# A fused adaLN attention and feed-forward block on eight cores: query and key weights in column halves, SA on TensorE, GA and SB on GpSimd, and another order in the attention units

## The chip, the cores and the metric

The kernel runs on all 8 cores of one Trainium2 chip. Each core computes one of the 8 batch entries, all with the same program and the same weights; nothing passes between cores. The metric is the device time in microseconds of the slowest core.

In the texts and rows, PE is TensorE's matrix product and PEld its weight load, DVE is VectorE, ACT is ScalarE, POOL is GpSimd, and SP issues the DMAs.

## The reference

```python
mod = (_silu(L0_c) @ L0_wmod).reshape(L0_c.shape[0], 6, 1, -1)
sa, ca, ga, sb, cb, gb = (mod[:, i] for i in range(6))
ga = (2 * (ga >= 0) - 1) * jnp.maximum(jnp.abs(ga), 0.25)      # gb likewise
h = _layernorm(x, axis=-1) * (1 + ca) + sa
x = x + ga * attention(h)      # 8 heads of width 64, softmax over 512 keys, then @ Wo + bo
h = _layernorm(x, axis=-1) * (1 + cb) + sb
x = x + gb * ffn(h)            # down(silu(gate(h)) * up(h)), hidden 1408, quantised weights
```

Everything is float32. Per core, x is 512 rows by 512 features. The six modulation vectors come from one vector c (512) and a 512x3072 matrix, 512 columns for each kind: SA, CA, GA, SB, CB, GB.

## The kernel before, in words

Each engine has its own instruction stream, written out by hand; semaphores join them, and an engine executes its stream in the order in which it is written. SP's DMAs go through one queue in written order. So an instruction that waits holds back all that stands behind it on its engine.

**Precision.** Products run in float32r. Each operand is split into a high part (a copy in float32r, `_hi`) and a low part (operand minus high part, `_lo`), and a product is the sum of three: hi·hi, lo·hi and hi·lo. The high part is a copy (`split_hi`, `proj_hi`, `v_his`, `weights_hi`, mostly on ACT), the low part a subtraction (`split_lo`, `proj_lo`, `v_los`, `weights_lo` on DVE; `attended`, `second_lo`, `hidden_lo` on POOL).

**Front.** The rows of x are normalised (ACT, `xn`), transposed by PE (`turn_norm`, line 580) into four banks, and turned into h by scale (1 + CA) and shift SA (`h32`, two quarters on ACT, two on DVE). CA and SA must be columns. The kernel gets a kind's column by scaling its 512x512 weights by silu(c) (per row of the contraction), adding the four 128-row blocks (`first_mod_product` on DVE for SA and CA, line 1050 and 1054; `mod_scaled` and `mod_added` for the later kinds), and summing over partitions with PE against ones (`mod_columns`, line 466, 64 columns wide). Between these steps PE executes transposes of a constant (`keep_warm`, line 575), whose results nobody reads. The numbers of these are `WARM_START` and its neighbours.

**Projections.** Query, key and value weights are loaded in halves of the contraction (`load_w`), and their high parts are made by POOL (query) and ACT (key, value). `project` makes Q and K of a pair of heads, 12 products of 128x128 with 128x512; `values` makes V of 128 rows, 12 products as well. Ahead of the units PE makes Q and K of pairs 0 and 1, the scores of units 0 and 1, the columns of GA, all values, and the row form of GA (`gate_rows`), with which POOL scales the output weights.

**Units.** Attention is done in 8 units u (half of the rows times a pair of heads). For each: `scores` (PE, two tiles of rows, line 489), `row_maxima` (DVE, 1094), `exps` (ACT, four tiles, 817), `row_recips` (DVE, 1099), `divide` (POOL, 1386), `turn` (PE transposes, 503), `weights_hi` and `weights_lo` (ACT 823, DVE 1107), `pv` (PE, 515 and 516), `lower_half` (ACT, 831) and `join_halves` (DVE, 1118), `attended` (POOL, 1398 and 1401). Scores are made one to two units ahead. In units 4 and 5 PE adds the output projections of the first half (`output`, 551); DVE adds them to x (`residual`) and takes moments. In unit 6 the second norm of the first half follows: `second_norm` (POOL, eight small operations, 1475 to 1489), `normalise2` (ACT 863, DVE 1168), `turn_half` (PE, 569), `modulate2` (ACT 871, DVE 1177), `second_hi` and `second_lo` (POOL, 1510). From unit 7 on PE works on the feed-forward part (`up`, 619, and `down`, 638 and 639).

POOL also makes the feed-forward weights float (`zero_point`, 1500), once ACT has looked at them (`look`, 850), and adds the bias to x (`bias_x`).

## Time and profile before

| | |
|---|---|
| time, median of 3 runs | 201.59 us (201.56 to 204.62) |
| the profiled execution's own time | 201.95 us |
| its span (first to last instruction, slowest core) | 200.2 us |
| spans of the cores | 198.7 to 200.2 us |
| PE, PEld | 183.7 (92%), 158.1 (79%) us |
| DVE, ACT, POOL | 122.6 (61%), 111.9 (56%), 109.8 (55%) us |
| DMA | 21.76 MB, mean 109 GB/s |

Some 1.75 us of the profiled execution lie outside its span. Busy shares are over the whole span. A busy PE is not a PE at its peak, as the ends of its matmuls are modelled.

### The profile page before, as it was taken

The numbers are of one execution on the slowest core, as the hardware profiler recorded it, in microseconds if no ns is written. First come the engines' busy times: TensorE is split into PE (matmuls) and PEld (weight loads), VectorE is DVE, ScalarE is ACT, GpSimd is POOL, SyncE is SP. The second block draws the span as 40 slices with busy tenths as digits, with TensorE's granted clock in tenths as the row PEclk, the third lists the DMA queues.
The fourth block names the chain that finished last, engine by engine and source line by source line (L and its number), as shares of the span: only waits on it lengthen the run. The fifth ranks groups of instructions, "written<-read, shape, count | busy, mean of one in ns | idle before, by whom it ended". The sixth has DMA issues, their size and how long they took to land.

```text
span 200.2 us, 3200 instructions; the slowest of 8 cores (198.7 to 200.2 us)
## 1 busy us (share of the span) xinstructions
PE 183.7 (92%) x1184; PEld 158.1 (79%) x1184; DVE 122.6 (61%) x221; ACT 111.9 (56%) x230; POOL 109.8 (55%) x155
## 2 busy tenths in 40 slices
PE   6998899899999979979799589999999999999991
PEld 6988677567887858856578389997999889999880
DVE  0566996935589987884788847625576214444212
ACT  3051769446698598886978857596246202544200
POOL 1021200199756879988676858677795624434220
PEclk9999999999999999999999958999999999999999
DMA  3999999993380008994150500000000011000011
GB/s 65 273 323 243 333 317 329 188 311 147 88 226 3 0 2 210 271 296 108 61 153 7 151 6 5 2 0 0 3 0 0 3 52 52 0 3 0 0 56 59
DMA packets 8562, 21.76 MB, mean 109 GB/s; under 512 B 864, under 2 KB 864, under 8 KB 8544
## 3 DMA queue, kind: packets, MB, share of 16 engines
q1 hardware_dynamic: 8544, 21.52, 37.1%
q8 instruction: 11, 0.18, 0.4%
q14 instruction: 7, 0.06, 0.1%
HBM read 20.47 MB, written 1.05 MB: 107 GB/s over the span
## 4 chain that ended last, share of the span: by engine, by line
PE 56%; DVE 16%; ACT 14%; POOL 6%; DMA 3%; issue 3%; SPq 1%; DVEq 0%; ACTq 0%
PE banks L619 18%; PE banks L450 6%; PE banks L639 5%; PE banks L638 5%; PE banks L533 5%; PE banks L503 4%; ACT square_out L850 4%; ACT pr L817 3%; DMA xr<-x 3%; PE banks L489 3%; PE banks L551 3%; ACT pt_hi L823 2%; DVE wmod_stage L1054 2%; DVE negmax L1094 2%; PE banks L515 2%
## 5 line engine op out<-in xcount | busy, mean ns | idle before, releaser
L1386 POOL TENSOR_SCALAR pr<-pr,rinv 128x512 f32<-128x512 f32 x32 | 24.0, 761 | 12.3 <-DVE rinv L1099 12.3
L619 PE MATMUL banks<-h_lo,w_ff 128*128 128x256 f32 x176 | 28.5, 283 | 0.0
L619 PE MATMUL banks<-h_hi,w_ff 128*128 128x256 f32 x176 | 28.3, 283 | 0.0
L1516 POOL TENSOR_TENSOR g_lo<-g,g_hi 128x256 fp32r<-128x256 f32 x22 | 16.3, 746 | 18.5 <-ACT g_hi L892 18.3
L1107 DVE TENSOR_TENSOR pt_lo<-banks,pt_hi 128x512 fp32r<-128x512 f32 x32 | 21.7, 685 | 7.4 <-ACT pt_hi L823 7.1
L817 ACT ACTIVATE pr<-banks,negmax 128x512 f32<-128x512 f32 x32 | 22.0, 689 | 6.1 <-DVE negmax L1094 6.0
L619 PEld LDWEIGHTS banks<-h_hi,w_ff 128*128 128x128 f32 x176 | 24.4, 192 | 0.2
L619 PEld LDWEIGHTS banks<-h_lo,w_ff 128*128 128x128 f32 x176 | 24.3, 192 | 0.2 <-POOL h_lo L1510 0.2
L1203 DVE SCALAR_TENSOR_TENSOR a_sb<-tanh_sb,banks 128x256 f32<-128x256 f32 x22 | 9.2, 419 | 21.0 <-ACT tanh_sb L886 21.0
L823 ACT ACTIVATE pt_hi<-banks 128x512 fp32r<-128x512 f32 x32 | 19.0, 597 | 4.0 <-PE banks L503 3.7
L503 PE MATMUL banks<-ident,pr 128*128 128x128 f32 x128 | 18.0, 285 | 2.8 <-POOL pr L1386 2.4
L892 ACT ACTIVATE g_hi<-g 128x256 fp32r<-128x256 f32 x22 | 9.1, 416 | 19.7 <-DVE g L1206 19.7
L503 PEld LDWEIGHTS banks<-ident,pr 128*128 128x128 f32 x128 | 14.9, 146 | 6.4 <-issue 5.2
L1094 DVE TENSOR_REDUCE negmax<-banks 128x2 f32<-128x1024 f32 x16 | 19.2, 1213 | 0.8 <-PE banks L489 0.8
L515 PE MATMUL banks<-pt_hi,v_sb 128*128 128x256 f32 x64 | 18.4, 317 | 1.3 <-DVE a L1118 1.2
L886 ACT ACTIVATE tanh_sb<-banks,sg_half 128x256 f32<-128x256 f32 x22 | 10.4, 472 | 13.7 <-PE banks L619 13.4
L639 PE MATMUL banks<-w_ff,g_lo 128*128 128x512 f32 x44 | 17.1, 390 | 0.0
L638 PE MATMUL banks<-w_ff,g_hi 128*128 128x512 f32 x44 | 17.1, 390 | 0.0
L575 PE MATMUL banks<-ident 128*128 128x128 f32 x114 | 15.4, 297 | 1.7 <-POOL ident L1374 1.7
L516 PE MATMUL banks<-pt_lo,v_sb 128*128 128x256 f32 x64 | 16.7, 292 | 0.0
L1500 POOL TENSOR_SCALAR w_ff<-w_raw 128x1536 fp32r<-128x1536 int32 x11 | 16.2, 1481 | 0.0
L850 ACT ACTIVATE square_out<-w_raw 128x1536 bf16<-128x1536 int32 x11 | 16.2, 1472 | 0.0
(139 smaller groups left out, 380.2 us busy)
## 6 DMA issues: line engine op xcount, KB each, us to landing
...
```

The lines of the kernel that those rows point to most:

```text
L503: mm = pe.transpose(TB[n % 2][:, j * HALF + st * P:j * HALF + (st + 1) * P], pr[:, u % 2, 2 * st + w, js], ident[:, :])
L515: pe.matmul(PVB[:, 0:HALF], lhs, pt_hi[:, w, j, :], start=(j == 0), stop=False)
L516: mm = pe.matmul(PVB[:, 0:HALF], lhs, pt_lo[:, w, j, :], start=False, stop=(j == KT - 1))
L619: mm = pe.matmul(bank[:, j * HALF:(j + 1) * HALF], lhs, rhs, start=(n == 0), stop=(n == KT * parts - 1))
L638: pe.matmul(Y[s], g_hi[:, m, cs], w_ff[m][:, 2, :], start=(m == 0), stop=False)
L639: mm = pe.matmul(Y[s], g_lo[:, m, cs], w_ff[m][:, 2, :], start=False, stop=last and not general)
L817: act.activation(pr[:, u % 2, n, :], SC[n], ACT.Exp, bias=negmax[:, u % 2, n:n + 1], scale=1.0, accum_out=ssum[:, u % 2, n:n + 1]).then_in ...
L823: act.activation(pt_hi[:, w, 2 * jj:2 * jj + 2, :], TB[n % 2].rearrange("p (j s) -> p j s", s=HALF), ACT.Copy).then_inc(pt_hi_done, 1)
L850: act.activation(square_out[m >= 2][:, :, :], w_raw[m][:, :, :], ACT.Square, accum_out=squares[:, m:m + 1]).then_inc(looked, 1)
L1094: dve.tensor_reduce(negmax[:, u % 2, 2 * st:2 * st + 2], psum[:, 2 * st:2 * st + 2, :], AXX, ALU.max, negate=True).then_inc(max_done, 1)
L1107: dve.tensor_tensor(pt_lo[:, w, js, :].rearrange(flat), TB[n % 2], pt_hi[:, w, js, :].bitcast(F32).rearrange(flat), ALU.subtract)\
L1386: pool.tensor_scalar(row_, row_, rinv[:, u % 2, n:n + 1], 1.0, ALU.mult, ALU.mult)\
```

## The change

**Weights.** The query and key weights are loaded and split in halves of columns (two pairs of heads each, all rows of the contraction) in place of halves of the contraction. A row piece is 1 KB in place of 2 KB. The DMA queue's order becomes query 0, key 0, value 0 and 1, GA, query 1, key 1, the rest as before. The second halves are needed in unit 0 only.

**SA.** DVE makes no product for SA. PE takes the raw weights of SA as its stationary operand and silu(c) as a moving operand of one column, 16 products ahead of the first norm transposes.

**GA and SB.** GA is scaled by POOL in place of ACT and added by POOL in place of DVE, between the two halves of the query weights and ahead of the gate. SB is added by POOL in place of DVE, in unit 0 between the two divisions.

**Front order.** The high part of h follows each quarter on ACT. Values 0 are made ahead of the first scores, and GA's columns between the two score tiles. There are 56, 1, 6 and 13 filling transposes in place of 84, 2, 8 and 16. PVB and TB[1] change places in the front's banks.

**Units 1 to 6.** PE's order is the same. On ACT, `exps` of tiles 2 and 3 move; on DVE, `row_maxima` and `row_recips`; on POOL, `attended` and `zero_point`.

```diff
-WARM_START, WARM_ROWS, WARM_SCALE, WARM_NORM = 84, 2, 8, 16
+WARM_START, WARM_ROWS, WARM_SCALE, WARM_NORM = 56, 1, 6, 13
...
+        def part_of(w, i):
+
+
+            if w < 2:
+                return slice(0, KT), slice(i * F // 2, (i + 1) * F // 2)
+            return slice(i * KT // 2, (i + 1) * KT // 2), slice(0, F)
...
             sp.wait_ge(mod_row_loaded[SA][2], 16)
-            load_w(0)
-            load_w(1)
+            load_half(0, 0)
+            load_half(1, 0)
+            load_half(2, 0)
+            load_half(2, 1)
             load_wmod(GA)
-            load_w(2)
+            load_half(0, 1)
+            load_half(1, 1)
             sp.dma_start(bv_h[:, :], b_v).then_inc(bv_loaded, 16)
-            load_w(3)
+            load_half(3, 0)
+            load_half(3, 1)
             load_wmod(GB)
...
+            def mod_from_rows(kind, bank):
+
+                pe.wait_ge(silu_step, 3)
+                for k in range(KT):
+                    pe.wait_ge(mod_row_loaded[kind][k], 16)
+                    for f in range(KT):
+                        mm = pe.matmul(bank[:, f:f + 1], wmod_st[kind][:, k, f * P:(f + 1) * P],
+                                       c_silu[:, k:k + 1], start=(k == 0 and f == 0),
+                                       stop=(k == KT - 1 and f == KT - 1))
                 mm.then_inc(mod_mm, 1)
...
             keep_warm(WARM_START)
+            mod_from_rows(SA, SC[0])
             for t in range(ST):
                 turn_norm(t)
                 if t < ST - 1:
                     keep_warm(WARM_ROWS)
-            mod_columns(SA, SC[0], 0)
             keep_warm(WARM_SCALE)
             mod_columns(CA, SC[1], 0)
             keep_warm(WARM_NORM)
 
 
-            for part in (0, 1):
-                project(0, 0, (part,))
-                project(1, 0, (part,))
+            for ks in ((0, 1), (2, 3)):
+                project(0, 0, (0,), ks)
+                project(1, 0, (0,), ks)
+            project(0, 0, (1,))
+            project(1, 0, (1,))
+            project(0, 1, (0,))
+            project(1, 1, (0,))
             projection(0, 0, 0, (2,))
             projection(1, 0, 0, (2,))
-            projection(0, 1, 0, (0, 2, 1))
-            projection(1, 1, 0)
+            project(0, 1, (2,))
+            project(1, 1, (2,))
+            projection(0, 1, 0, (1,))
+            projection(1, 1, 0, (1,))
+            values(0)
             scores(0, 0)
+            mod_columns(GA, PJ, 0)
             scores(0, 1)
-            mod_columns(GA, PJ, 0)
-            values(0)
             values(1)
...
-            for f in (0, 2):
                 act.wait_ge(h32_even_done, f // 2 + 1)
                 act.activation(hT_hi[:, f, :], h32[:, f, :], ACT.Copy).then_inc(h_hi_even, 1)
             split_hi(1, 0)
-            split_hi(1, 1)
+            split_hi(2, 0)
+            split_hi(2, 1)
             act.wait_ge(bq_ready, 1)
             proj_hi(0, 0)
             proj_hi(1, 0)
-            mod_scaled(GA)
             proj_hi(0, 1)
-            split_hi(2, 0)
-            split_hi(2, 1)
             proj_hi(1, 1)
+            v_his(0)
+            split_hi(1, 1)
             exps(0, range(4))
-            v_his(0)
             v_his(1)
...
-                elif u < 6:
+                elif u == 5:
                     exps(u + 1, (2,))
                 if u == 0:
                     mod_scaled(SB)
                     proj_hi(2, 0)
                     proj_hi(2, 1)
+                if u == 6:
+                    normalise2(0)
                 if u:
                     lower_half(u - 1, 1)
                 if u == 1:
+                    exps(2, (2, 3))
                     proj_hi(3, 1)
-                if u in (2, 3):
+                if u == 2:
+                    exps(3, (2,))
+                if u == 3:
+                    exps(4, (2, 3))
+                weights_hi(u, 1, 0)
+                if u in (0, 4):
                     exps(u + 1, (2,))
-                weights_hi(u, 1, 0)
-                if u < 2:
-                    exps(u + 1, (2,))
-                elif u < 6:
+                if u in (2, 5):
                     exps(u + 1, (3,))
                 weights_hi(u, 1, 1)
-                if u < 2:
+                if u in (0, 4):
                     exps(u + 1, (3,))
                 if u == 0:
                     proj_hi(3, 0)
                 if u == 6:
-                    normalise2(0)
+                    modulate2(0)
                     exps(7, (2, 3))
-                    modulate2(0)
+                    second_hi(0)
...
-            first_mod_product(SA)
...
             split_lo(0, 0)
-            split_lo(0, 1)
             for f in range(KT):
                 wait_h_hi(dve, f)
                 dve.tensor_tensor(hT_lo[:, f, :], h32[:, f, :], hT_hi[:, f, :].bitcast(F32), ALU.subtract)\
                     .then_inc(h_lo_done, 1)
             split_lo(1, 0)
-            split_lo(1, 1)
+            split_lo(2, 0)
+            split_lo(2, 1)
             proj_lo(0, 0)
             proj_lo(1, 0)
+            split_lo(0, 1)
             proj_lo(0, 1)
-            mod_added(GA)
-            split_lo(2, 0)
             proj_lo(1, 1)
+            v_los(0)
             row_maxima(0, 0)
+            take_columns(GA)
             row_maxima(0, 1)
-            take_columns(GA)
-            split_lo(2, 1)
             row_recips(0, 0)
             row_recips(0, 1)
-            v_los(0)
             v_los(1)
+            split_lo(1, 1)
             row_maxima(1, 0)
...
-                if u == 0:
-                    mod_added(SB)
...
+                for pair in (2 * i, 2 * i + 1):
+                    ns = slice(pair * P, (pair + 1) * P)
+                    pool.tensor_scalar(W_hi[0][:, :, ns], w_st[0][:, :, ns], QSCALE, 1.0, ALU.mult, ALU.mult)\
+                        .then_inc(w_hi_done[0], 1)
+                if i == 0:
+                    pool.wait_ge(silu_step, 3)
+                    mod_scaled(GA)
+            mod_added(GA)
             gate_columns(0, GA)
             diagonal(0)
             divide(0, 0)
...
                 if u == 6:
+                    attended(4)
                     second_norm(0)
                 divide(u + 1, 0)
-                if 0 < u < 5:
+                if u == 0:
+                    mod_added(SB)
+                if u == 6:
+                    zero_point(4)
```

PE's front before, from the last norm transposes (line 580) to the key projections. The stage 0 weights are SA's, stage 1 CA's:

```order
L580 MATMUL banks<-ident_49,xn_104 128x128 x4
L466 MATMUL banks<-ones_50,wmod_stage0_105 128x64 x4
L575 MATMUL banks<-ident_49 128x128 x8
L466 MATMUL banks<-ones_50,wmod_stage1_106 128x64 x4
L575 MATMUL banks<-ident_49 128x128 x16
L450 MATMUL banks<-hT_hi_97,Wq_hi_91 128x512 x8
L450 MATMUL banks<-hT_hi_97,Wq_lo_92 128x512 x8
L450 MATMUL banks<-hT_lo_98,Wq_hi_91 128x512 x8
L450 MATMUL banks<-hT_hi_97,Wk_hi_93 128x512 x4
L450 MATMUL banks<-hT_lo_98,Wk_hi_93 128x512 x4
L450 MATMUL banks<-hT_hi_97,Wk_lo_94 128x512 x4
```

and after, the start, and then the same place as above:

```order
L598 MATMUL banks<-ident_49 128x128 x56
L487 MATMUL banks<-c_silu_55,wmod_stage0_105 128x1 x16
L603 MATMUL banks<-ident_49,xn_104 128x128 x4
...
L598 MATMUL banks<-ident_49 128x128 x6
L478 MATMUL banks<-ones_50,wmod_stage1_106 128x64 x4
L598 MATMUL banks<-ident_49 128x128 x13
L462 MATMUL banks<-hT_hi_97,Wq_hi_91 128x512 x8
L462 MATMUL banks<-hT_hi_97,Wq_lo_92 128x512 x8
L462 MATMUL banks<-hT_hi_97,Wk_hi_93 128x512 x8
L462 MATMUL banks<-hT_lo_98,Wq_hi_91 128x512 x8
L462 MATMUL banks<-hT_lo_98,Wk_hi_93 128x512 x8
L462 MATMUL banks<-hT_hi_97,Wk_lo_94 128x512 x8
```

SA's sum has moved ahead of the norm transposes and is 16 products one column wide; the key's high product has moved ahead of the products with h's low part.

POOL before, from the query weights to the gate's diagonal:

```order
L1529 TENSOR_SCALAR Wq_hi_91<-w_stage0_99 128x1024 x2
L1439 TENSOR_SCALAR gate_sign_60<-modc_59 128x4
...
L1466 TENSOR_SCALAR gate_diag_79<-ident_49,gate_col_62 128x128 x4
L1386 TENSOR_SCALAR pr_82<-pr_82,rinv_71 128x512 x4
L1424 TENSOR_TENSOR w_stage3_102<-w_stage3_102,gate_a_77 128x512 x4
L1432 TENSOR_SCALAR Wo_hi_89<-w_stage3_102 128x1024 x2
```

and after, from the query weights to the gate's first step (stage 2 is GA's):

```order
L1557 TENSOR_SCALAR Wq_hi_91<-w_stage0_99 128x4x128 x2
L1443 TENSOR_SCALAR wmod_stage2_107<-wmod_stage2_107,c_silu_55 128x512 x4
L1557 TENSOR_SCALAR Wq_hi_91<-w_stage0_99 128x4x128 x2
L1435 TENSOR_TENSOR wmod_stage2_107<-wmod_stage2_107 128x1024
L1437 TENSOR_TENSOR wmod_stage2_107<-wmod_stage2_107 128x512
L1466 TENSOR_SCALAR gate_sign_60<-modc_59 128x4
```

Four scalings and two additions now stand between POOL's query weights and the gate.

ACT before, in unit 6: `pt_hi` is `weights_hi`, `pr` is `exps`, `c` is `lower_half`, line 863 `normalise2`, 871 `modulate2`, 878 `second_hi`:

```order
L823 ACTIVATE pt_hi<-banks 128x512 [waits ring_ready]
L817 ACTIVATE pr,ssum<-banks,negmax 128x512
L823 ACTIVATE pt_hi<-banks 128x512 [waits ring_ready]
L831 ACTIVATE c_85<-banks 64x256 [waits joined,pv_ready]
L823 ACTIVATE pt_hi<-banks 128x512 [waits ring_ready] x2
L863 ACTIVATE xn_0_136<-xr,shift,rstd 128x512 [waits shift2_done]
L817 ACTIVATE pr,ssum<-banks,negmax 128x512 [waits max_done]
L817 ACTIVATE pr,ssum<-banks,negmax 128x512
L871 ACTIVATE h_32_0_144<-banks,modc 128x256 [waits norm2_turned]
L871 ACTIVATE h_32_0_144<-banks,modc 128x256
L831 ACTIVATE c_85<-banks 64x256 [waits joined,pv_ready]
L878 ACTIVATE h_hi_140<-h_32_0_144 128x256 [waits h2_32_first] x2
```

and after, with 892, 900 and 907 for these three:

```order
L852 ACTIVATE pt_hi<-banks 128x512 [waits ring_ready]
L846 ACTIVATE pr,ssum<-banks,negmax 128x512
L852 ACTIVATE pt_hi<-banks 128x512 [waits ring_ready]
L892 ACTIVATE xn_0_136<-xr,shift,rstd 128x512 [waits shift2_done]
L860 ACTIVATE c_85<-banks 64x256 [waits joined,pv_ready]
L852 ACTIVATE pt_hi<-banks 128x512 [waits ring_ready] x2
L900 ACTIVATE h_32_0_144<-banks,modc 128x256 [waits norm2_turned]
L900 ACTIVATE h_32_0_144<-banks,modc 128x256
L846 ACTIVATE pr,ssum<-banks,negmax 128x512 [waits max_done]
L846 ACTIVATE pr,ssum<-banks,negmax 128x512
L907 ACTIVATE h_hi_140<-h_32_0_144 128x256 [waits h2_32_first] x2
L860 ACTIVATE c_85<-banks 64x256 [waits joined,pv_ready]
```

`normalise2` has moved ahead of `lower_half` of unit 5, the last two exponentials behind `modulate2`, and `lower_half` of unit 6 behind `second_hi`. On DVE the row maxima of unit 7's second tile stand behind `normalise2` now, and the reciprocals behind `modulate2`. On POOL `attended(4)` stands ahead of `second_norm(0)` at unit 6's start, and `zero_point(4)` between the two divisions for unit 7.

## Rows read from the trace of the kernel before

**Rows 1.** Spans and granted clock by core, two of the eight.
```profile
core 5: 200.2 us, clock 0.983
...
core 6: 198.9 us, clock 1.000
```

**Rows 2.** Busy time by stretch: PE, PEld, DVE, ACT, POOL, clock, DMA share.
```profile
84.00:98.00 14.00, 11.71 (x85) 9.24 (x84) 9.13 (x17) 11.47 (x28) 11.88 (x23) 1.00 0.60 188
...
112.00:128.00 16.00, 12.86 (x84) 12.21 (x83) 11.35 (x23) 10.94 (x23) 11.96 (x22) 0.79 0.15 46
```

**Rows 3.** Timeline, 12 to 36: start, length, engine, line, operation.
```profile
12.27 0.49 DVE L1050 TENSOR_SCALAR wmod_stage<-wmod_stage,c_silu 128x512 f32<-128x512 f32 x1
...
15.84 2.46 DVE L1054 SCALAR_TENSOR_TENSOR wmod_stage<-wmod_stage,c_silu 128x512 f32<-128x512 f32 x3
...
18.36 1.10 PE L466 MATMUL banks<-ones,wmod_stage 128*128 128x64 f32 x8 [0.62 <-DVE wmod_stage L1054]
...
21.88 2.17 PE L450 MATMUL banks<-hT_hi,Wq_hi 128*128 128x512 f32 x8 [0.66 <-ACT hT_hi L909]
...
33.86 1.66 PE L489 MATMUL banks<-qk 64*128 64x512 f32 x12
```

**Rows 4.** Line 344: the eight DMAs of SA's and CA's rows, issue and landing.
```profile
L344 SPq DMA_DIRECT2D wmod_stage<-wmod x8: 429/479/758, 3.0 to 6.9; - x8
...
DMA to landing us min/median/max: 6.9/7.7/9.0
```

**Rows 5.** Line 348: its first DMA, GA's weights, issue and landing.
```profile
L348 SPq DMA_DIRECT2D wmod_stage<-wmod x1: 1267/1267/1267, 14.0 to 14.0; - x1
...
DMA to landing us min/median/max: 13.7/13.7/13.7
```

**Rows 6.** Chain that ended last: the value products ahead of unit 0.
```profile
46.12 5.67 PE banks L533 x24
```

**Rows 7.** Waits of PE: in total, times, longest.
```profile
PE banks L569 <- DVE xn L1168: 2.7, 1, 2.7
...
PE banks L503 <- POOL pr L1386: 2.4, 3, 1.0
...
PE banks L515 <- DVE a L1118: 1.2, 2, 1.0
...
PE banks L533 <- DVE Wv_lo L1075: 0.9, 1, 0.9
```

**Rows 8.** Timeline of POOL, 54 to 68.
```profile
55.05 2.68 POOL L1386 TENSOR_SCALAR pr<-pr,rinv 128x512 f32<-128x512 f32 x2 [1.14 <-DVE rinv L1099]
...
63.94 4.09 POOL L1416 TENSOR_SCALAR wmod_stage<-wmod_stage,c_silu 128x512 f32<-128x512 f32 x4
```

**Rows 9.** Groups by line and shape, 0 to 142: busy, mean ns.
```profile
L817 ACT ACTIVATE pr<-banks,negmax 128x512 f32<-128x512 f32 x32 | 22.0, 689 | 6.1 <-DVE negmax L1094 6.0
...
L1408 POOL TENSOR_TENSOR wmod_stage<-wmod_stage 128x1024 f32<-128x1024 f32 x1 | 2.4, 2386 | 0.0
```

**Rows 10.** Line 1386, POOL's division: min, median, max ns.
```profile
L1386 POOL TENSOR_SCALAR pr<-pr,rinv x32: 683/692/1587, 42.9 to 117.3; 128x512 f32<-128x512 f32 x32
```

**Rows 11.** Timeline of unit 6, 110 to 124.
```profile
110.08 0.25 DVE L1161 BATCH_NORM_AGGREGATE mv<-stats 128x2 f32<-128x6 f32 x2
...
111.48 0.19 POOL L1475 TENSOR_SCALAR veps<-mv 128x2 f32<-128x2 f32 x1
...
113.94 0.19 POOL L1489 TENSOR_SCALAR shift<-newt 128x2 f32<-128x2 f32 x1
...
115.33 0.54 DVE L1168 TENSOR_SCALAR xn<-xr,mv,rstd 128x512 f32<-128x512 f32 x1
...
116.02 1.94 PE L569 MATMUL banks<-ident,xn 128*128 128x128 f32 x8 [2.68 <-DVE xn L1168]
...
116.64 1.36 POOL L1386 TENSOR_SCALAR pr<-pr,rinv 128x512 f32<-128x512 f32 x2 [1.16 <-DVE rinv L1099]
...
120.47 2.92 POOL L1510 TENSOR_TENSOR h_lo<-h,h_hi 128x256 fp32r<-128x256 f32 x4 [1.29 <-ACT h_hi L878]
```

78 lines of the change are left out of this document (38 added, 40 removed).

## The prediction

> **What bounds the kernel now.** I read the cores first, then the busy time by stretch, then PE's waits, then the timeline around the long ones. The slowest core spans 200.2 us at a mean clock of 0.983, a core at full clock 198.9 [rows 1]. So part of the span is clock. PE is the path: it is busy 92% of the span, and its long waits all lie ahead of the feed-forward part. They are 2.7 us for DVE's normalised rows, 2.4 in three waits for POOL's divided weights, 1.2 for DVE's joined halves and 0.9 for the low part of the value weights [rows 7]. Two stretches hold most of the idle time: in 84 to 98 PE is busy 11.71 of 14 us while POOL is busy 11.88 of them, and in 112 to 128 it is busy 12.86 of 16 at a clock of 0.79 [rows 2]. That clock is an average of the two levels: 0.21 x 16 / 0.5 = 6.7 us ran at 1.2 GHz in place of 2.4. The wait of 2.68 us at 113 to 116 stands right before it [rows 11].
>
> Ahead of all this lies a chain that PE only fills with transposes: DVE's products for SA and CA from 12.27 to 18.30, PE's column sums at 18.36, h, the first projection at 21.88 [rows 3].
>
> The profiled execution took 201.95 us, 1.75 over its span and 0.36 over the median of 201.59. I sum against 201.95 and take off 0.36 at the end.
>
> **Term A, the front.** DVE's SA products go. They took half of 12.27 to 18.30, but CA cannot simply move up by 3.0 us: the eight row DMAs are issued from 3.0 to 6.9 and take longer one after the other, 6.9 to 9.0, so SA's first land at 9.9 and CA's last at 15.9 [rows 4]. The last of three additions (2.46 / 3 = 0.82) then ends at 16.7. PE is no earlier: eight records of the nearest kind take 1.10 [rows 3], so the 16 products for SA, 32 records, take some 4 us, from 9.9 to 14. Behind them stand 19 transposes and six more of filling. Eight transposes took 1.94 at 1.2 GHz [rows 11], 0.12 each at the full clock, so 3.0 in all: 17.0. CA's columns start there in place of 18.36: 1.4 us gained, less than half of the apparent sum, and with no slack on either side.
>
> The 48 products of the first projections filled 21.88 to 33.86 [rows 3], 11.98 us. A row of 24 products takes 5.67, 0.236 each [rows 6], so 48 take 11.3. The new order drops most of the waits, as the key's high product covers the low parts: 0.7 gained. The value weights now land ahead of GA, and the 0.9 us wait for their low part goes [rows 7]. That is 1.4 + 0.7 + 0.9 = 3.0 gained.
>
> GA gives part of it back. It is issued at 14.0 and lands at 27.7 [rows 5]. The order of the queue changes, but as many bytes stand before GA, so I leave 27.7. POOL then scales it, 4 x 0.69 [rows 10], and ends at 30.5. It makes the second half of the query weights, as large as two divisions, 1.4, is at 31.9, and adds: 2.39 [rows 9] and half of it, 3.6 in all. GA's product is ready at 35.5. PE comes to it after projections (ending 33.86 - 2.1 = 31.8), 12 value products (2.8) and half of the 12 score products (0.8): 35.4. So with POOL undisturbed, the wait is 0.1.
>
> POOL isn't undisturbed. Two divisions took 2.68 in place of 1.38, and four scalings 4.09 in place of 2.77, both while DVE was adding wide tiles [rows 8, 10]: 1.3 us more each time. The two additions here meet DVE's low part of the second query half, which is released at the same moment. I take 0.8 for it, between 0 (no meeting) and 2.6 (two such losses, and PE waits for both). The gate's chain behind GA's columns loses cover too: 24 value products (5.67) stood there, now 12 and six score products (2.8 + 0.8), 2.1 less. I take 0.6 of it, between 0 and 2.1. Term A is -3.0 + 0.1 + 0.8 + 0.6 = -1.5, between -2.9 and +1.8.
>
> The Trainium skill ("SBUF — State Buffer", section Who interferes with whom) says that a DVE instruction with two SBUF inputs and a GpSimd instruction that reads SBUF share one port pair, and whichever starts first holds it to its end. The long POOL rows agree. By that rule both engines' work for GA would be laid end to end, a rival below.
>
> **1 KB pieces.** No row has them. The bound from below is 0; from above I take 10% on the 1 MB that stands before the value weights, 0.3 us by the landing rates here. Nothing on the path waits for it: the first projection waits for h. I take 0.
>
> **Term B, units 0 to 5.** PE's order is the same, so only waits can go: 2.4 for POOL and 1.2 for DVE, 3.6 at most [rows 7]. In unit 1 the sum of SB leaves DVE and two exponentials move up, so the division for unit 2 comes earlier; in unit 4 the joined half no longer stands behind the row maxima, which ends a wait of 1.0 [rows 7]. But POOL has to carry 3.6 us more (SB's addition), and GA's scaling and addition before, and it was busy 85% of 84 to 98, 2.1 us short of full [rows 2]. It divides, makes a_hi and a_lo for the output products, and converts weights there, whatever the order. I take the one wait that doesn't hang on POOL, -0.9, between 0 (POOL's sum sets the pace) and -2.1 (its idle time all used).
>
> **Term C, units 6 and 7.** Here the order costs. Before: moments ready at 110.33, `second_norm` starts at 111.48 and ends at 114.13, DVE's rows at 115.33 to 115.87, PE turns them at 116.02; the division for unit 7's second tile starts at 116.64, POOL's h_lo at 120.47 [rows 11]. After: `attended(4)` moves up, so the shift is ready 1.15 us earlier. On ACT, though, `normalise2` stands ahead of `lower_half`, so ACT waits for the shift, then normalises, and only then comes `lower_half`; behind it, in turn, are DVE's join, ACT's and DVE's weights and DVE's own `normalise2`. The 1.15 are used up: PE turns at the old moment.
>
> Behind that turn, the exponentials of tiles 2 and 3 now wait for the maxima (behind `normalise2` on DVE) and for `modulate2` on ACT. Counted from PE's turn: half of the turn (0.5 at the full clock), two `modulate2`, two exponentials at 0.69 [rows 9], then the reciprocals behind DVE's `modulate2`. With 0.55 a piece for `modulate2` (less than an exponential) and an allowance of 0.4 for the reciprocals and the handovers, that is 0.5 + 1.1 + 1.4 + 0.4 = 3.4 us, against 0.6 before. The division thus starts 2.8 later, ends after 1.4, `attended(5)` takes 1.2 (before, from 118.00 to 119.18, where POOL's idle time of 1.29 ahead of 120.47 begins), and h_lo starts at 3.4 + 1.4 + 1.2 = 6.0 after the turn, against 4.45. PE meanwhile does one `pv` and stands before unit 7's transposes, which need the division. The first `up` needs h_lo. So 1.6 us are lost, at whatever clock. It is between -1.0 (the shift's gain kept) and +3 (the clock stays low over both waits; the low 6.7 us cost 1.3 between the two cores of [rows 1]).
>
> **Sum.** -1.5 - 0.9 + 1.6 = -0.8, so 201.15 for a profiled execution, **200.8 us** as a median.
>
> **Rivals.**
>
> *Unit 6 costs nothing* (27%). The waiting `normalise2` and the late division are hidden, as POOL and ACT come to them earlier than I think. For it: PE waited 2.68 us there anyway. Against: three moved steps all lengthen the same chain. Then -1.5 - 0.9 = -2.4: 199.2; with the clock held as on the core of 198.9 as well, 1.3 less, 197.9.
>
> *The clock falls in the front* (13%), the slower side. From 10 to 14 PE now executes products of one column, with a gap before them, where full transposes stood. The one fall in the trace came after PE had idled 2.68 us [rows 11], and 6.7 us ran at 1.2 GHz. Whether such thin products hold the clock no row shows. If it falls for that long while PE makes SA, the norm transposes and CA's columns, its work in these takes up to 6.7 / 2 = 3.4 more, and all of it is on the path: -0.8 + 3.4 = +2.6, or 204.2. It decides from 0.8 on: with more than that lost in the front, the kernel is slower than before.
>
> *POOL and DVE laid end to end* (15%). The additions of GA and SB both meet DVE's two-input subtractions: 2.6 in place of 0.8 in the front, and 0.7 more in unit 0, where the division waits behind SB. -0.8 + 2.5 = +1.7: 203.3.
>
> *The change doesn't free CA's sum* (inside term A, not a case of its own): if CA's rows land 0.5 later or the thin products take longer than their nearest kind, 1 us of the 1.4 is left: 201.2.
>
> **Chances.** Forecast 45%, the three rivals 27, 13 and 15. The range takes the forecast, most of each rival, and leaves out the clock-held corner and the pile-up of two slow ones: 197.6 to 204.4. Two per cent, 4.0 us, is about what a measurement of this kernel can tell from no change: faster needs less than 197.6, which only the first rival in its best form reaches with more of term B, 12%; slower needs over 205.6, two slow rivals at once, 5%; within 83%.
>
> **What the profile after would show.** Right: CA's columns at about 17.0 and the first projection 1.5 to 2 us earlier; GA's additions on POOL as the last thing that PE waits for ahead of unit 0, near 35.5 to 37; unit 4's `pv` without a wait for the joined half; in unit 6, PE's turn after a wait of 2.5 to 3 us and then a second wait of about 2 us, for POOL's division, with the clock low. Wrong: a clock below 1.00 in 10 to 20; no second wait in unit 6; a POOL idle for over 2 us in units 3 and 4, which would mean that term B is larger. It would also be wrong if SP's queue brings GA later than 28.

## The result, and the profile after

| | before | after |
|---|---|---|
| time, median | 201.88 us (201.56 to 204.62, 4 runs) | 207.43 us (206.14 to 207.76, 4 runs) |
| ratio | | 1.0265, 95% interval 1.0242 to 1.0288 |
| the profiled execution | 201.95 us, span 200.2 | 207.76 us, span 205.7 |

The change is slower, by 5.5 us, and the time lies outside the range given (197.6 to 204.4). In some executions, whatever the kernel, one die or core is several per cent longer than the rest at a lower clock: the medians and ratios of the experiments leave such executions out, and of the one trace among them (c1, whose core 6 took 210.1 us) core 1 is read.

The cores of the profiled execution, which answer to [rows 1]:

```profile
core 0: 205.7 us, clock 0.954
core 1: 201.5 us, clock 0.983
...
core 6: 204.0 us, clock 0.966
```

Before, the cores lay within 1.5 us; now six lie at 201.4 to 203.0 and two above. So there are two questions: what costs a common core 2 us, and what costs the slowest another 4. Busy time by stretch, first of core 0, then of core 1 (us, busy time of PE, PEld, DVE, ACT and POOL, granted clock, DMA share, GB/s):

```profile
10.00:20.00 10.00, 9.96 (x62) 9.98 (x61) 3.46 (x9) 2.94 (x4) 1.97 (x3) 0.66 1.00 311
...
36.00:48.00 12.00, 10.42 (x39) 7.07 (x37) 4.50 (x8) 4.98 (x11) 8.46 (x15) 0.72 0.80 256
```

```profile
10.00:20.00 10.00, 10.00 (x79) 10.00 (x78) 3.78 (x10) 3.52 (x6) 2.27 (x3) 0.83 0.96 304
...
36.00:48.00 12.00, 10.42 (x55) 7.23 (x52) 7.54 (x10) 7.62 (x16) 10.03 (x17) 1.00 0.80 258
```

Between 10 and 20 us the clock falls on every core, to the lower level (1.2 GHz in place of 2.4): 0.34 x 10 / 0.5 = 6.8 us of it on core 0, 0.17 x 10 / 0.5 = 3.4 on core 1. Before, it was 1.00 there on all eight. PE is busy in all 10.00 us of it on core 1: busy time alone does not show that the clock will hold. Core 0 falls a second time after 36: 0.28 x 12 / 0.5 = 6.7 us. Core 6 does too, for 3.4.

The front of core 1, timeline of PE and POOL, with one instruction of DVE:

```profile
10.36 3.80 PE L487 MATMUL banks<-c_silu,wmod_stage 128*128 128x1 f32 x32
...
18.27 1.00 PE L478 MATMUL banks<-ones,wmod_stage 128*128 128x64 f32 x8
...
21.18 2.53 PE L462 MATMUL banks<-hT_hi,Wq_hi 128*128 128x512 f32 x8 [0.47 <-ACT hT_hi L937]
...
27.67 3.98 POOL L1443 TENSOR_SCALAR wmod_stage<-wmod_stage,c_silu 128x512 f32<-128x512 f32 x4 [8.05 <-DMA wmod_stage<-wmod]
...
31.74 1.32 POOL L1557 TENSOR_SCALAR Wq_hi<-w_stage 128x512 fp32r<-128x512 f32 x2
...
33.09 1.23 DVE L1103 SCALAR_TENSOR_TENSOR Wq_lo<-w_stage,Wq_hi 128x1024 fp32r<-128x1024 f32 x1 [2.42 <-POOL Wq_hi L1557]
...
33.14 3.44 POOL L1435 TENSOR_TENSOR wmod_stage<-wmod_stage 128x1024 f32<-128x1024 f32 x1
...
36.66 1.27 POOL L1437 TENSOR_TENSOR wmod_stage<-wmod_stage 128x512 f32<-128x512 f32 x1
...
37.98 1.10 PE L478 MATMUL banks<-ones,wmod_stage 128*128 128x64 f32 x8 [1.58 <-POOL wmod_stage L1437]
```

CA's columns (L478) stand at 18.27. The 18.36 of [rows 3] is core 5's; the median of the cores was 17.88 before and is 18.71 now, so they come later and not earlier. GA's product is ready at 37.93, and PE waits 1.58 for it. All eight cores wait for it, for 1.3 to 1.6 us; on cores 0 and 6 alone the clock falls behind it. On core 0 the same wait ends at 39.40, and the products behind it run at half clock, 2.07 in place of 1.21 us for four:

```profile
39.40 1.50 PE L478 MATMUL banks<-ones,wmod_stage 128*128 128x64 f32 x8 [1.58 <-POOL wmod_stage L1437]
...
42.40 2.07 PE L556 MATMUL banks<-Wv_hi,hT_hi 128*128 128x512 f32 x4
```

PE's waits on core 1 (total, times, longest), against [rows 7]:

```profile
PE banks L592 <- DVE xn L1195: 2.9, 1, 2.9
PE banks L526 <- POOL pr L1413: 1.9, 2, 1.0
...
PE banks L478 <- POOL wmod_stage L1437: 1.6, 1, 1.6
PE banks L574 <- POOL a_lo L1428: 1.5, 1, 1.5
...
PE banks L538 <- DVE a L1145: 0.7, 1, 0.7
```

The totals mix places. Of POOL's 1.9, 0.96 is unit 7's, so in units 0 to 5 the waits for its divisions went from 2.4 to 0.9; in unit 4 one of 0.84 for DVE's pt_lo stands in place of one for the division. The 0.7 for the joined half is unit 2's, where it was 0.24. Unit 4's own wait for the join, 0.96 before, is gone, but PE waits there a little later for POOL's a_lo, with which it starts the output product. Timeline of PE before (core 5), and of PE and POOL after (core 1):

```profile
97.09 0.39 PE L515 MATMUL banks<-pt_hi,v_sb 128*128 128x256 f32 x1 [0.96 <-DVE a L1118]
```

```profile
95.20 0.37 PE L538 MATMUL banks<-pt_hi,v_sb 128*128 128x256 f32 x1
...
97.16 0.73 POOL L1428 TENSOR_TENSOR a_lo<-a,a_hi 128x256 fp32r<-128x256 f32 x1
...
97.95 0.50 PE L574 MATMUL banks<-Wo_hi,a_hi 128*128 128x512 f32 x1 [1.55 <-POOL a_lo L1428]
```

Unit 6 of core 1, against [rows 11]:

```profile
112.44 0.19 POOL L1516 TENSOR_SCALAR shift<-newt 128x2 f32<-128x2 f32 x1
...
112.66 0.81 ACT L892 ACTIVATE xn<-xr,shift,rstd 128x512 f32<-128x512 f32 x1 [1.20 <-POOL shift L1516]
113.50 0.38 ACT L860 ACTIVATE c<-banks 64x256 f32<-64x256 f32 x1
...
115.14 0.55 DVE L1195 TENSOR_SCALAR xn<-xr,mv,rstd 128x512 f32<-128x512 f32 x1
...
115.84 1.73 PE L592 MATMUL banks<-ident,xn 128*128 128x128 f32 x8 [2.94 <-DVE xn L1195]
...
119.41 1.36 POOL L1413 TENSOR_SCALAR pr<-pr,rinv 128x512 f32<-128x512 f32 x2 [3.99 <-DVE rinv L1126]
...
120.24 1.06 PE L526 MATMUL banks<-ident,pr 128*128 128x128 f32 x8 [0.96 <-POOL pr L1413]
...
121.94 2.79 POOL L1537 TENSOR_TENSOR h_lo<-h,h_hi 128x256 fp32r<-128x256 f32 x4
```

ACT waits 1.20 us for the shift, `lower_half` comes behind it, and PE turns the rows 4.63 us after unit 6's second tile (111.21), where it was 4.36 (111.66 to 116.02). The division then starts 3.57 after the turn (before 0.62), and h_lo 6.10 after it (before 4.45).

**Where the 5.5 us are.** The slowest core before (5) against the slowest after (0), by the starts of PE's instructions:

| stretch | before | after | difference | forecast |
|---|---|---|---|---|
| to the first projection | 21.88 | 22.59 | +0.7 | -1.4 |
| its 48 products | 11.98 | 11.44 | -0.5 | -0.7 |
| from there to unit 0's transposes | 17.77 | 21.38 | +3.6 | +0.6 |
| unit 0's to unit 6's transposes | 56.79 | 57.02 | +0.2 | -0.9 |
| unit 6's second tile to `down` | 42.92 | 44.46 | +1.5 | +1.6 |

The third row holds the wait for GA (+1.6), the wait for the value weights that went (-0.9) and the second fall (core 1 took 13.00 us from GA's columns to unit 0, core 0 16.01: +3.0).

That is the slowest core's loss. A common core's 2 us are another sum: by the medians of the eight cores, unit 0's transposes start at 51.37 before and 51.20 after, so the front's losses and gains cancel, and the stretch from unit 6's second tile to `down` takes 42.44 before and 44.69 after. So unit 6 costs the common core its 2 us, and the second fall and the longer first one cost the slowest another 4.

### The profile page after: what moved, and what is told of

The parts are those of the page before. It is cut to its first block, busy times and chain, and to the rows that moved or that the text cites. A ratio compares the mean times of both kernels' runs of the same rounds, so it can differ in the third digit from the quotient of the medians.

```text
span 205.7 us, 3173 instructions; the slowest of 8 cores (201.4 to 205.7 us)
## 1 busy us (share of the span) xinstructions
PE 186.7 (91%) x1172; PEld 161.3 (78%) x1172; DVE 116.9 (57%) x213; ACT 109.9 (53%) x226; POOL 122.7 (60%) x165
## 3 DMA queue, kind: packets, MB, share of 16 engines
HBM read 20.47 MB, written 1.05 MB: 105 GB/s over the span
## 4 chain that ended last, share of the span: by engine, by line
PE 42%; POOL 17%; DVE 11%; ACT 11%; DMA 11%; issue 4%; SPq 2%; POOLq 0%; ACTq 0%; DVEq 0%
PE banks L642 17%; DMA wmod_stage<-wmod 11%; PE banks L556 5%; PE banks L662 5%; PE banks L661 5%; POOL pr L1413 3%; ACT square_out L879 3%; PE banks L574 3%; ACT pr L846 3%; DVE pt_lo L1134 3%; POOL wmod_stage L1443 2%; PE banks L512 2%; DVE negmax L1121 2%; POOL w_ff L1527 2%; ACT pt_hi L852 2%
## 5 line engine op out<-in xcount | busy, mean ns | idle before, releaser
L642 PE MATMUL banks<-h_hi,w_ff 128*128 128x256 f32 x176 | 28.8, 286 | 0.0
L642 PEld LDWEIGHTS banks<-h_hi,w_ff 128*128 128x128 f32 x176 | 24.9, 195 | 0.2
L526 PE MATMUL banks<-ident,pr 128*128 128x128 f32 x128 | 17.3, 277 | 4.4 <-POOL pr L1413 3.9
L526 PEld LDWEIGHTS banks<-ident,pr 128*128 128x128 f32 x128 | 14.1, 141 | 8.1 <-issue 5.5
L921 ACT ACTIVATE g_hi<-g 128x256 fp32r<-128x256 f32 x22 | 9.2, 418 | 19.7 <-DVE g L1233 19.7
L879 ACT ACTIVATE square_out<-w_raw 128x1536 bf16<-128x1536 int32 x11 | 16.2, 1475 | 0.0
L1527 POOL TENSOR_SCALAR w_ff<-w_raw 128x1536 fp32r<-128x1536 int32 x11 | 16.2, 1475 | 0.0
L512 PE MATMUL banks<-qk 64*128 64x512 f32 x96 | 15.6, 437 | 0.4 <-ACT pr L846 0.3
```

The lines of the kernel that those rows point to most:

```text
L512: mm = pe.matmul(SC[2 * st + w], qk[rows, pair, q_part, cols_], qk[rows, pair, k_part, :], start=(q_part == Q_HI and k_part == K_HI), stop ...
L526: mm = pe.transpose(TB[n % 2][:, j * HALF + st * P:j * HALF + (st + 1) * P], pr[:, u % 2, 2 * st + w, js], ident[:, :])
L642: mm = pe.matmul(bank[:, j * HALF:(j + 1) * HALF], lhs, rhs, start=(n == 0), stop=(n == KT * parts - 1))
L879: act.activation(square_out[m >= 2][:, :, :], w_raw[m][:, :, :], ACT.Square, accum_out=squares[:, m:m + 1]).then_inc(looked, 1)
L1527: pool.tensor_scalar(w_ff[m][:, :, :], w_raw[m][:, :, :], -ZERO_POINT, 1.0, ALU.add, ALU.mult)\
```

## The experiments

Kernels of one set ran on one chip, each against the kernel before on that chip.

| set | kernel | median us | ratio | 95% interval |
|---|---|---|---|---|
| 1 | e1 SA as before | 204.25 | 1.008 | 1.0047 to 1.0113 |
| 1 | e2 SA 64 columns | 205.03 | 1.0136 | 1.0067 to 1.0205 |
| 1 | e3 GA as before | 206.96 | 1.0202 | 1.013 to 1.0275 |
| 1 | e4 unit 6 as before | 203.76 | 1.0039 | 1.0015 to 1.0064 |
| 2 | c1 changed again | 205.93 | 1.0113 | 1.0086 to 1.0141 |
| 2 | e5 before, SA one column | 205.18 | 1.008 | 1.0058 to 1.0102 |
| 2 | e6 three mended | 202.39 | 0.9947 | 0.9921 to 0.9973 |
| 3 | e7 mended, SB on DVE | 200.70 | 0.994 | 0.9914 to 0.9966 |
| 3 | e8 mended, SA one column | 202.12 | 1.0018 | 0.9989 to 1.0047 |
| 3 | e9 mended, GA on GpSimd | 202.53 | 1.0038 | 1.0015 to 1.0061 |
| 3 | e10 changed, GA's wait filled | 204.95 | 1.0126 | 1.0083 to 1.017 |
| 4 | c3 changed, third time | 207.76 | 1.0278 | 1.022 to 1.0336 |
| 4 | e12 GA's wait filled | 205.06 | 1.0158 | 1.0093 to 1.0223 |
| 4 | e13 mended, other orders | 198.88 | 0.9867 | 0.9781 to 0.9953 |
| 4 | e14 mended, unit 6 as changed | 205.28 | 1.011 | 1.0017 to 1.0202 |
| 5 | e15 the kernel of e13 again | 198.36 | 0.9838 | 0.9817 to 0.9859 |

The kernel before took 202.75, 203.46, 201.84, 202.13 and 201.91 us (medians of sets 1 to 5). Sets 2 and 4 ran on one chip.

### SA's operand of one column

e1, SA undone:

```diff
-            mod_from_rows(SA, SC[0])
+            mod_columns(SA, SC[0], 0)
+            first_mod_product(SA)
```

> The changed kernel with SA alone as before: DVE's products, the 64 columns wide sum behind the norm transposes, 84, 2, 8 and 16 fillers. Theory clock (the one-column products make the clock fall, and the slowest core loses 3 to 4 us by it): no fall between 10 and 20 us on any core, the first projection at 21.5 to 22, and the time falls from 207.4 to 203 to 204. Theory GA (the loss is GpSimd's late product for GA, with the wait and the clock fall at 40 us behind it): the fall in the front goes too, but cores with a fall at 40 us stay, and the time is 206 or more. Theory unit 6 (the front loses nothing net): 207, as CA's sum comes 1 us later again.

No core fell between 10 and 20; the first projection came at 19.9 to 20.8, earlier than the 21.5 to 22 expected. Two cores fell at 39 to 40, and the time, 204.3, lies between the theories. But both theories took the 207.4 of another chip as their base. Set 1 ran with the clock of 0.81 of a section below, and with that the changed kernel itself stands at 1.0113 (c1), against 1.0080 here, with overlapping intervals. So e1 shows that the fall goes with SA's change, and not what it costs.

e2, the same products with a wide moving operand:

```diff
-                    mm = pe.matmul(bank[:, f:f + 1], wmod_st[kind][:, k, f * P:(f + 1) * P],
-                                   c_silu[:, k:k + 1], start=(k == 0 and f == 0),
+                    mm = pe.matmul(bank[:, f * 64:(f + 1) * 64], wmod_st[kind][:, k, f * P:(f + 1) * P],
+                                   c_silu[:, k:k + 1].to_broadcast([P, 64]), start=(k == 0 and f == 0),
```

> The changed kernel, with silu(c) repeated to 64 columns as the moving operand of SA's 16 products; weights, order and place are the same. If it is the single column that lets the clock fall (theory columns), no core falls between 10 and 20 us, the 16 products take 2.2 to 4.4 us and the time is 203 to 204. If the clock falls because of the place (a gap before the products, waits for the rows of the weights), it falls at 11.6 to 14.6 us as in the changed kernel and the time is 207.

Timeline of core 0, and its stretch 10 to 20:

```profile
10.53 3.68 PE L487 MATMUL banks<-c_silu,wmod_stage 128*128 128x64 f32 x32
...
17.10 1.10 PE L478 MATMUL banks<-ones,wmod_stage 128*128 128x64 f32 x8 [0.16 <-DVE wmod_stage L1084]
```

```profile
10.00:20.00 10.00, 9.47 (x85) 8.99 (x83) 4.83 (x12) 4.56 (x8) 1.52 (x3) 1.00 0.98 294
```

It is the single column: 64 columns take no longer (3.68 against 3.80 us), no core falls, and CA's columns stand at 16.2 to 17.3, where the forecast had 17.0. The place and the weights were the same. The time missed its 203 to 204 and is no better than c1's: PE now reached GA earlier, waited up to 1.84 us for it, and two cores fell at 38 to 40 us, behind that wait.

e5 puts the one column into the kernel before (with 56, 1, 6 and 13 fillers), e8 into the mended kernel (e6, below).

```diff
             keep_warm(WARM_START)
+            mod_from_rows(SA, SC[0])
...
-            mod_columns(SA, SC[0], 0)
...
-            first_mod_product(SA)
```

> The kernel before with SA's sum alone changed: one-column products ahead of the norm transposes, 56, 1, 6 and 13 fillers, no DVE product for SA. Theory clock: all cores fall at 11 to 15 us, CA's sum at 18.2 to 19.7 and the first projection at 21.2 to 22.6 as in the changed kernel, so nothing is gained and up to 1 us lost: ratio 1.000 to 1.006. With GA on ACT and DVE PE does not wait for it, so there is no fall at 40 us. If instead the one-column products alone carry the loss, the ratio is 1.015 or more.

> The mended kernel with SA's moving operand back at one column. Theory clock: all cores fall to 0.5 at 11 to 15 us, CA's sum from 16.7 to 18.2 or 19.6, and the slowest core loses 1.5 to 2.5: ratio 1.001 to 1.007 (0.995 with the wide operand). If the one column costs nothing by itself, 0.995.

e5: all cores fell, CA's columns came at 18.2 to 19.6, and it is 0.8% slower, a little over the theory's range. e8: all fell, 1.0018 against 0.994 (e7) on the same chip, so 0.8% again (e8 keeps SB on GpSimd, which between e6 and e7 moved the ratio by 0.001). This pair is what prices the fall. Stretch 10 to 20 of core 1, first of e8, then of e7:

```profile
10.00:20.00 10.00, 10.00 (x63) 10.00 (x63) 3.46 (x9) 2.93 (x4) 1.57 (x3) 0.66 0.99 303
```

```profile
10.00:20.00 10.00, 9.21 (x82) 8.73 (x80) 4.91 (x12) 4.66 (x8) 1.50 (x3) 1.00 1.00 311
```

### GA on GpSimd, and the second fall

e3 undid GA's part in the changed kernel:

```diff
             proj_hi(1, 0)
+            mod_scaled(GA)
             proj_hi(0, 1)
...
-            split_lo(0, 1)
+            mod_added(GA)
             proj_lo(0, 1)
...
-                if i == 0:
-                    pool.wait_ge(silu_step, 3)
-                    mod_scaled(GA)
-            mod_added(GA)
```

> The changed kernel with GA scaled by ACT and added by DVE, as before; the second query half's low part behind values 1. Theory clock (front): the first fall stays on all cores, PE's wait for GA's columns of about 1.6 us and the second fall at 40 us on cores 0 and 6 go; the slowest core gains about 3, 204.0 to 204.5. Theory GA (the GA product is the main loss): 202.5 to 203.5. If POOL's later work in units 0 and 1 (GA's 8 us of POOL) is what costs, unit 1 also starts 1 us earlier.

1.0202, worse than expected and not conclusive: seven cores fell for 6.8 us in the front, and PE, at a granted clock of 0.81 from 29 to 46 us, came late to GA and didn't wait for it at all.

e9 is the mended kernel with GA's part as changed, that is, with the edit above taken back.

> The mended kernel with GA scaled and added by GpSimd, as changed (one-column SA and unit 6 stay mended). The front reaches the first scores at 34.3 to 35.5, and GpSimd has GA's product at 36.5 to 37.5. Theory GA: PE waits 1 to 2 us ahead of GA's columns, some cores fall to 0.5 at 38 to 40 us and the ratio is 1.000 to 1.005. If ACT and DVE are no quicker with GA: 0.995.

1.0038 against 0.994: 1.0%, as expected. All eight cores waited for GA, 1.5 to 2.0 us, and two of them fell. Timeline of core 1, where PE waits 1.61 us (1 to 2 expected) and runs at half clock behind it, and its stretch 36 to 48:

```profile
36.28 1.10 PE L478 MATMUL banks<-ones,wmod_stage 128*128 128x64 f32 x8 [1.61 <-POOL wmod_stage L1436]
...
38.80 2.07 PE L556 MATMUL banks<-Wv_hi,hT_hi 128*128 128x512 f32 x4
```

```profile
36.00:48.00 12.00, 11.72 (x52) 8.44 (x53) 5.97 (x9) 6.54 (x14) 9.05 (x17) 0.86 0.70 207
```

e10 and e12 are the changed kernel with the wait filled; c3 is the changed kernel beside e12.

```diff
             scores(0, 0)
+            keep_warm(12, SC[2])
             mod_columns(GA, PJ, 0)
```

> The changed kernel, with 12 filling transposes (1.4 us at full clock) between the first scores and GA's columns, where PE waits for GpSimd. Where the clock falls at 40 us because of this wait, no core falls there now and the slowest core gains 1.5 to 3 us (ratio 1.010 or less); where the 26 to 45 us run at 0.81 and PE hardly waits, the fillers cost up to 1.4 us: ratio 1.012 to 1.018.

> The changed kernel once more, beside a kernel that differs only in 12 transposes. The ratio was 1.0265 on a chip whose clock is 1.00 from 20 to 110 us except for falls, and 1.011 on one that runs 26 to 45 us at 0.81. If the second fall at 40 us is the difference between these, then a chip without the 0.81 stretch gives 1.022 to 1.028 with cores fallen at 40 us, and one with it 1.010 to 1.014 without any.

> The changed kernel with 12 filling transposes ahead of GA's columns, on the same chip as the run above. Theory second fall: no core at 0.5 between 36 and 50 us, and on a chip without the 0.81 stretch the time is 1.0 to 1.5% below the run above (2 to 3 us); the unfilled waits of the cores that don't fall are the same length. If filling only moves the wait, the two agree within 0.3%.

e10 gave 1.0126 on a chip without the 0.81 stretch, a little over its 1.010. The pair on one chip: 1.0278 without fillers, 1.0158 with. Stretch 36 to 48 of core 0, c3 and then e12:

```profile
36.00:48.00 12.00, 10.46 (x49) 7.05 (x50) 5.99 (x10) 6.13 (x13) 9.07 (x16) 0.86 0.87 258
```

```profile
36.00:48.00 12.00, 11.86 (x69) 8.56 (x66) 7.53 (x10) 7.79 (x16) 10.03 (x17) 1.00 0.80 258
```

In c3 all eight cores waited for GA, 1.5 to 1.6 us, and four of them stand at 0.86; in e12 no wait is over 0.2 us, and all stand at 1.00. GA's columns start at 38.1 to 39.6 in both. Twelve transposes whose results nobody reads, with no dependency changed, are worth 2.4 us on the slowest core (1.2% of 202). The two intervals just touch, but no execution of e12 (205.0 to 206.3) came near one of c3 (206.9 to 208.1).

### The clock of 0.81

c1 and c2 are the changed kernel and the one before, unedited.

> The changed kernel once more, on the chip of the runs beside it. If the loss is a matter of the first chip, the ratio is 1.01 or less here; if it belongs to the kernel, 1.02 to 1.03, with a fall to a granted clock of 0.5 at 11 to 15 us on every core. A granted clock of 0.81 between 26 and 45 us, which the four runs above had on their chip, shows here again if it goes with the chip and not with the edits.

> The kernel before, for its trace on this chip. If the clock of 0.81 between 26 and 45 us belongs to the chip, it shows here too; if it comes from the denser order of the changed front, it doesn't. No fall at 10 to 20 us by either theory.

Both kernels showed it (first c1, then c2, core 1), so it doesn't come from the change:

```profile
28.00:44.00 16.00, 15.69 (x67) 11.94 (x65) 8.45 (x12) 7.65 (x15) 13.60 (x20) 0.82 0.99 300
```

```profile
30.00:46.00 16.00, 15.81 (x72) 11.73 (x72) 9.80 (x15) 9.56 (x19) 6.62 (x14) 0.83 0.93 298
```

Nor does it go with the chip, as I had put it: c3 of set 4 ran on the chip of set 2 and had none. Where it is there, PE comes later to GA's columns (its first scores on core 1 start at 36.46 in place of 35.44, the first projection at 21.05 and 21.18), waits 0.3 us in place of 1.6, and no core of c1's trace falls at 40: ratio 1.0113 in place of 1.0265 and 1.0278. The time of the changed kernel thus hangs on a clock that the kernel doesn't set. GA's columns in c1, core 1:

```profile
37.85 1.29 PE L478 MATMUL banks<-ones,wmod_stage 128*128 128x64 f32 x8 [0.31 <-POOL wmod_stage L1437]
```

The Trainium skill ("TensorE: Matmul & The Clock Gate", section Seeing it yourself) says that once three cores of a die run dense matmuls a current limit takes the die to 13 of 16 clock pulses, and holds it while the load lasts. The level agrees (0.81); that it lasts while the load does is not what these traces show: it lasted 8 to 15 us in sets 1 and 2 (and came back for some us later on some cores), and the profiled executions of sets 3 to 5 and the first ones had none, with all eight cores at the same work.

### Unit 6

e4, the changed kernel with unit 6 in the order of before:

```diff
-                if u == 6:
-                    normalise2(0)
                 if u:
                     lower_half(u - 1, 1)
...
                 if u == 6:
+                    normalise2(0)
+                    exps(7, (2, 3))
                     modulate2(0)
-                    exps(7, (2, 3))
-                    second_hi(0)
                 lower_half(u, 0)
+                if u == 6:
+                    second_hi(0)
```

DVE's row maxima and reciprocals, and POOL's `attended(4)` and `zero_point(4)`, went back too. e14 is the mended kernel e7 without these edits.

> The changed kernel with unit 6 in the order of before on ACT, DVE and POOL (attended(4) and zero_point(4) back at the end of unit 5). By term C as predicted the order costs 1.6 us: 207.4 falls to 205.6 to 206, and unit 7's transposes start 11 us after unit 6's in place of 12.3. If unit 6's order costs nothing: 207.4 within 0.4. The falls in the front and at 40 us stay as they are in either case.

> SA 64 columns wide, GA early on ACT and DVE, SB on DVE, and unit 6 in the changed order. Against the same with unit 6 as before (0.994): by term C the order costs 1.6 us, ratio 1.002 (0.999 to 1.005), the turn of the rows starts at the same distance from unit 6's transposes, and unit 7's transposes come 0.8 to 1.0 us later against it. If unit 6 costs nothing: 0.994.

e4 gave 1.0039; against 1.0113 of c1, of another set but with the 0.81 stretch too, that is 0.7% or 1.5 us. (Its 203.8 us are below the 205.6 to 206 expected, as that took a fall at 40 us for granted, and there was none.) e14 gave 1.011 against 0.994 (e7, another set), above its 0.999 to 1.005 and more than unit 6 alone, as three of its cores also fell between 23 and 35 us, each just behind a wait of 2.0 to 2.3 us. So the times alone don't price unit 6, and the stage decides. From unit 6's second tile to `down`, median of the cores, it is 42.64 (e4) against 44.69 (after), and 44.82 (e14) against 42.77 (e7): the order costs 2.05 us in both pairs, and 1.5 between the slowest cores above, where the one before has a low clock for 6.8 us there and the one after for 3.4.

### The mended kernels

e6 joins the edits of e2, e4 and e3, with GA's scaling on ACT ahead of the first copies. e7 also returns SB's addition to DVE. e13 is e6 with GA's scaling behind the first two copies, its addition behind the third on DVE, and SB's addition in two pieces. e15 is e13 unedited, e16 is e13 with SA as in e1. Of e13's edits, those of the two additions:

```diff
             proj_lo(0, 1)
+            mod_added(GA)
             proj_lo(1, 1)
...
                 divide(u + 1, 0)
                 if u == 0:
-                    mod_added(SB)
+                    mod_added(SB, (0,))
                 divide(u + 1, 1)
+                if u == 0:
+                    mod_added(SB, (1,))
```

> The changed kernel with three edits: SA's moving operand 64 columns wide, unit 6 in the order of before, GA scaled by ACT ahead of the projections' copies (it lands at 27.7) and added by DVE behind them. If the three suspects (clock in the front, GA's wait, unit 6) are the whole loss: no fall at 10 to 20 us, CA's sum at 16.5 to 17, GA's columns without a wait by 36, unit 0's transposes at 49 to 49.5 in place of 51.3 and the slowest core at 198 to 198.5, ratio 0.985 to 0.995. If the units lose something of their own, it stays above 1.000.

> The kernel with the three edits mended (SA 64 columns wide, unit 6 as before, GA early on ACT and DVE), and SB added by DVE at unit 0's end as before. In the mended kernel unit 1's transposes start 7.3 us after the key's last transposes of unit 0, against 5.5 before, and unit 2's 2.9 after the middle of unit 1, against 4.3. If GpSimd's addition of SB causes the first number, it falls to 5.5 to 6 here; if unit 2 then keeps its 2.9 to 3.0, the ratio falls by 0.7% (0.987 to 0.989); if the 1.3 us come back there, the ratio stays at 0.995.

> SA 64 columns wide, unit 6 as before, GA scaled by ACT behind the copies of the first two query projections (on four cores it landed at 27.9 and held these copies back for 1.2 us) and added by DVE behind the third; SB added by GpSimd in two pieces around the second division of unit 0. If the waits named are the ones that count: values 0 without a wait for the first key pair on any core, unit 1's transposes 6.0 to 6.5 us after the middle of unit 0 and unit 2's 2.9 after the middle of unit 1, ratio 0.985 to 0.990; if not, 0.994 as before.

> The best kernel so far once more (SA 64 columns wide, unit 6 as before, GA on ACT behind two copies and on DVE behind the third, SB in two pieces on GpSimd), in more rounds: 0.9867 had an interval of 0.978 to 0.995. If its stages hold (unit 0's transposes at 48.3, 21.2 us from there to unit 2's, 35.05 to unit 6's, 42.5 to down), the ratio is 0.982 to 0.988; in a stretch with the clock at 0.81 between 26 and 45 us it is 0.988 to 0.993.

> The same kernel with SA alone as in the kernel before (product on DVE, sum behind the norm transposes, 84, 2, 8, 16 fillers). If SA on TensorE is worth what the forecast gave it once the clock holds, CA's sum comes 1.0 to 1.4 us later (17.7 to 18.3 against 16.9) and the ratio is 0.4 to 0.7% over the run above. If something else paces the front (the landing of GA, at 25.5 to 27.9, or the value weights), the two agree within 0.2%.

| median of the cores, us | before | after | e6 | e7 | e13 | e15 | e16 |
|---|---|---|---|---|---|---|---|
| unit 0's transposes | 51.37 | 51.20 | 50.27 | 48.86 | 48.27 | 48.16 | 48.69 |
| to unit 2's | 21.94 | 21.97 | 22.45 | 22.22 | 21.20 | 21.18 | 21.18 |
| to unit 6's | 34.86 | 35.06 | 35.06 | 35.05 | 35.04 | 35.05 | 35.06 |

e6 0.9947: the three repairs turn the loss into a gain; it ran with the 0.81 stretch, hence 50.27. Its "no fall at 10 to 20 us" held on seven cores: core 2 fell at 18.5 us, for 3.4, though SA's operand was 64 columns wide, right behind a wait for CA's product.

```profile
18.11 1.67 PE L478 MATMUL banks<-ones,wmod_stage 128*128 128x64 f32 x8 [2.03 <-DVE wmod_stage L1085]
```

e7 0.994: SB is a wash, as unit 1's transposes come 1.4 us earlier and unit 2's lose 1.3 again (its second expectation). e13 0.9867, e15 0.9838: the split keeps both, and the stretch to unit 2 takes 21.20 in place of 22.22. e16 has only two executions to compare, 198.67 and 198.76, against 198.17, 198.36 and 198.94 of e15: no ratio, and the difference isn't shown in the time. In the front it is there: CA's columns stand at 17.49 in e16 and 16.91 in e15 (medians), 0.6 us apart where 1.0 to 1.4 were expected.

The two also show a gain that has nothing to do with SA. From CA's columns to the first projection the kernel before takes 3.5 us; e16, with the same fillers, takes 2.9, and e5, with the fillers of the changed kernel but the order of before, mostly 3.4. What e16 has and e5 hasn't is the new order of ACT's copies of h: the high part follows each quarter. e15's waits, which answer to those after (core 5):

```profile
PE banks L592 <- DVE xn L1196: 2.7, 1, 2.7
...
PE banks L574 <- POOL a_lo L1429: 1.6, 1, 1.6
PE banks L526 <- POOL pr L1414: 1.4, 2, 0.9
```

The waits for GA and for the value weights are gone; the one for a_lo is left.

## Why the prediction was wrong

**The bound: right.** PE is the path, and the losses found above are PE waiting or PE at the lower clock. But the stretch of [rows 2] at 112 to 128 was the one example of a fall, and I took the clock as a matter of unit 6.

**Term A: the failed step.** "The 16 products for SA take some 4 us" was right (3.80). "CA's columns start at 17.0" holds only with the clock up: 16.2 to 17.3 in e2, 18.2 to 19.7 in the changed kernel. I had the rival ("Whether such thin products hold the clock no row shows") and gave it 13% without a row against it; it came on all eight cores of every kernel with the one column, and is the sign of being wrong that I had named. Its price of up to 3.4 was a fair bound: 1.3 (core 1) to 2.7 (core 0) against 17.0. By itself it costs 0.8% (e8 against e7; e5 agrees).

With the clock up, the front comes out as forecast, but by luck: the first projection stands at 19.83 in e15 for 21.41 before (medians), 1.6 us earlier. Moving SA gives 0.6 of it and not 1.4; I had counted from the row of core 5, whose CA columns were 0.5 later than the median. The 0.6 of the path from CA's columns to the projection I had not counted at all. What is left lies between two chips and has no experiment.

**GA: mis-sized, and its worst part not seen.** I took 0.8 for the meeting of POOL and DVE between 0 and 2.6. It is 2.3: the scalings took 3.98 for 2.77, the additions 4.71 for 3.6. PE's wait was 1.6 where terms of 0.1 and 0.8 stood. The gate's chain, 0.6 in the sum, cost nothing: PE came to the gate's rows without a wait. What I didn't have is that a wait of this length can make the clock fall behind it, for 3.4 or 6.8 us, though I had read such a fall behind the 2.68 us of unit 6. That decides the slowest of eight cores: c3 against e12 is 1.2%. The rival that laid the engines end to end had the mechanism in the front, but its 203.3 lacked the clock.

**The 48 products, the value weights, GA's landing: right.** 11.44 us for 11.3; no wait for Wv_lo; GA at 27.67 for 27.7.

**Term B: wrong in sign.** I took -0.9 for the join's wait in unit 4. That wait (0.96) did go, but PE waits 1.55 for POOL's a_lo in its place, and the output product starts 8.9 us after unit 4's transposes where it was 8.7. `attended` is the next to be late; that POOL's order makes it so (it divides first) no run tests. The waits for POOL's divisions went down by 1.5, and others came up. Units 0 to 6 took 0.2 more.

**Term C: right in mechanism, near in size.** The shift came 1.05 us earlier against unit 6's second tile (forecast 1.15) and was used up on ACT, and the turn came 0.27 later where I had the old moment; the division 3.57 after the turn (forecast 3.4), h_lo 6.10 (6.0). It is +1.5 us between the slowest cores (+1.6), and 2.05 in the pairs that differ in this order alone or nearly. The second wait was 1.0 in place of 2 on core 1, 2.1 on core 0.

**Sum.** -0.8 was forecast and +5.5 came: 5.3 of the difference stand in the front (+3.8 for -1.5), 1.1 in term B. I priced each slow rival alone and gave two at once 5%. Both came, and the second of them with a fall of its own.
